# Spherical convolution block on one core: product stores, weight packets, wave buffers and the place of the group average changed

## Chip, cores and metric

The kernel runs on one core of a Trainium2 chip. The metric is the device time of one execution in microseconds (us). The input is 8 samples of 128 channels on a grid of 64 latitudes by 128 longitudes, float32, 33.6 MB; the output has the same size.

## The reference

A block of a spherical neural operator, with channels `C = 128`, cut to what matters:

```
x = x + block(groupnorm(x))                    # 32 groups of 4 channels, per sample
y  = layernorm_c(x_gn) * ln1_g + ln1_b         # over the channels of each pixel
xf = rfft(y, longitudes) ; xf = einsum(xf, legendre * quadrature)
yf = einsum('bihw,oihw->bohw', xf[:, :, :32, :32], w_r + 1j * w_i)
y  = irfft(einsum(yf, legendre)) + conv1x1(x_gn, skip_w) + skip_b
y  = gelu(y) ; z = layernorm_c(y) * ln2_g + ln2_b
block = gelu(y + conv1x1(gelu(conv1x1(z, fc1)), fc2))
```

Only 32 degrees by 32 orders of the spectrum are mixed. In a triangle (degree not below order) that is 528 pairs, each with its own complex 128 x 128 matrix: 69 MB of weights, which outweigh every other input.

## The kernel before, in words

The program is written out engine by engine, in the order in which each executes, with semaphores between them. It has three stages.

**Forward transform.** Eight samples in turn, each in eight batches `r` of eight latitudes. POOL normalizes a batch in place (`group_norm`), TensorE transposes it into PSUM (`transposes`), DVE takes its row statistics from PSUM in two halves (`row_sums`, e = 0 and 1), ACT copies each half to SBUF (`copy_half`), POOL and ACT make the layer norm's scale from the statistics of two batches (`row_variance`, `row_std`, `row_scale`), and POOL multiplies it into the table of cosines and sines (`scaled_table`). Three batches later (`LAG = 3`) TensorE makes the Fourier waves (`longitudes`). ACT copies them out of PSUM into a wave buffer `zf` (`waves_out`, L768) and sends the buffer to a scratch in DRAM (`park_waves`, L774). It has two such buffers, by the parity of the batch. `s_fo` counts the landed parks of a buffer; a copy into a buffer waits for its last park, and SP waits for all parks of a sample before it reads the scratch back turned, in runs of 512 B, one sample later (`turn_waves`, L291). From these TensorE makes the Legendre sums (`latitudes`).
SP also loads the sample after next, a quarter at a time (`load_quarter`), and the first three chunks of weights in four pieces each (`load_piece`): chunk 0 during the second sample, chunks 1 and 2 during the eighth.

The group norm of sample s+1 is made ready during sample s. DVE's statistics of its 16 blocks of 512 pixels are spread over the first six batches by the table `STATS` (`group_sums`), `group_moments` closes them after batch 5's. TensorE averages them over the groups of four channels by one small product into two columns of bank 7 (`group_average`, L513), at r = 6, between the transposes of batch 6 and the longitudes of batch 3. At the same r DVE waits for the average (`group_variance`, L935) between the two halves of its row sums, and ACT and DVE make the scale (`group_std`, `group_scale`), for which POOL waits at r = 7.

**Mixing.** 16 chunks `j` of 33 terms. A chunk's weights are 33 x 2 x 128 floats per partition, 33,792 B, in one of four slots. TensorE centres the chunk's spectra (`centre`), DVE scales them (L1023), TensorE multiplies each of the terms by its real and imaginary matrices (`product`, L595). Term t of a chunk goes to the 16 rows of PSUM that begin at 32 (t % 4), column block t // 4. ACT copies two of these row blocks to SBUF (`copy_product`, L823), DVE the other two (L1036), and ACT stores the four from there (`store_chunk`, L834) into `spec_y`, indexed by row, chunk and term; as the terms of a row block are every fourth one, each run is one term, 512 B. Two product buffers take turns: the copies of chunk j+2 wait for the stores of chunk j. The product of chunk j+2 waits for the copies of chunk j. SP reloads a slot (`load_weights`, L275) when its product is done.

```
275  sp.dma_start(wt[s], w_spec[j, :, :, :, :]).then_inc(s_wl[s], 64)
834  nc.scalar.dma_start(spec_y[:, j, q:TERMS:4, :],
```

After the last reload SP orders the inverse table (`inv_legendre`), the first sample again, and the products of the first twelve chunks, then those of the last four, with terms on partitions (`load_products`).

**Inverse.** The inverse Legendre sums (L649, `inverse_slice`, copied by DVE at L1056 and turned through a scratch), then per sample eight steps of the inverse Fourier transform, the skip convolution and the two-layer network. The first sample's four slices stand between the mixing and the steps.

Of the kernel before, what the change touches and what calls it, by code (L numbers as in the profile page):

```python
# [8 lines left out]
ACT = mybir.ActivationFunctionType  # L9
# [11 lines left out]
TERMS = MODES + 1  # L21
# [3 lines left out]
BATCHES = LAT // BATCH  # L25
TOTAL = B * BATCHES
LAG = 3
STATS = (2, 3, 3, 2, 3, 3)
SLOTS = 4
PIECES = ((0, 8), (8, 16), (16, 24), (24, TERMS))  # L30
STEP = 1024
STEPS = PIX // STEP
# [13 lines left out]
def build(nc, x, w_spec, dft, legendre, inv_legendre, inv_dft, ident, group_avg, center, one_sht,  # L46
          skip_t, fc1_t2, fc2_pad, columns, spec_x, spec_y, out):
    ctx = ExitStack()
    with ctx:
# [21 lines left out]
        dft_s = [arena[:, at + s * BATCH * COMP:at + (s + 1) * BATCH * COMP].rearrange("p (l k) -> p l k", k=COMP)  # L71
                 for s in range(2)]
        at += 2 * BATCH * COMP
        zf = [arena[:, at + s * HALF * C:at + (s + 1) * HALF * C] for s in range(2)]
        assert at + 2 * HALF * C <= SLOTS * WEIGHTS
        u = [extra[:, s * BATCH * C:(s + 1) * BATCH * C].rearrange("p (l c) -> p l c", c=C) for s in range(4)]
        c_leg = extra[:, COMP * C:COMP * C + CHUNKS * TERMS].rearrange("p (j t) -> p j t", t=TERMS)

# [103 lines left out]
        s_ua = sem("s_ua")  # L182
        s_dft = sem("s_dft")
        s_de = sem("s_de")
        s_fo = [sem(f"s_fo{s}") for s in range(2)]
        s_zh = [sem(f"s_zh{s}") for s in range(2)]
        s_leg = sem("s_leg")
        s_xe = sem("s_xe")
# [76 lines left out]
        def _(sp):  # L265
# [6 lines left out]
                sp.dma_start(wt[s][:, t0:t1, :, :], w_spec[j, :, t0:t1, :, :]).then_inc(s_wl[s], 16)  # L272

            def load_weights(j, s):
                sp.dma_start(wt[s], w_spec[j, :, :, :, :]).then_inc(s_wl[s], 64)  # L275

            def turn_waves(p, h, half, on_steps, on_drain):

                if half == 0:
                    for e in range(2):  # L280
                        sp.wait_ge(s_fo[e], 64 * (2 * p + h))
                elif on_steps:
                    sp.wait_ge(s_dft, (2 * p + h) * BATCHES + 1)
                elif on_drain:
                    sp.wait_ge(s_leg, 2 * (2 * p + h) - 2)
                src = scratch[1 - h].rearrange("(p l c) -> p l c", p=128, c=C)
                for r in range(2):
                    for e in range(2):
                        k = 64 * e + 32 * r + 16 * half
                        to = 64 * r + 32 * e  # L290
                        sp.dma_start(zh[1 - h][to:to + 32, 16 * half:16 * half + 16, :],  # L291
                                     src[k:k + 16, :, :].rearrange("k l c -> l k c")).then_inc(s_zh[half], 16)
# [10 lines left out]
            def forward(p, h, on):  # L303
                s = 2 * p + h
                for r in range(BATCHES):
# [7 lines left out]
                            sp.wait_ge(s_tb, s * BATCHES)  # L313
                            load_quarter(s + 1, 1 - h, LOADS - 1)
                    if isinstance(s, int):
                        if s == 1 and r % 2:
                            load_piece(0, 0, r // 2)
                        if s == B - 1 and 1 <= r <= 4:
                            if r == 1:
                                sp.wait_ge(s_tb, (B - 1) * BATCHES)  # L320
                            load_piece(1, 1, r - 1)
                        if s == B - 1 and r >= 5:
                            sp.wait_ge(s_tb, (B - 1) * BATCHES + 2 * (r - 5) + 2)
                            load_piece(2, 2, r - 5)
                        if s == B and r == 0:
                            sp.wait_ge(s_tb, TOTAL)
                            load_piece(2, 2, 3)
# [168 lines left out]
        def _(pe):  # L496
# [49 lines left out]
            def forward(p, h, on):  # L546
                s = 2 * p + h
                for r in range(BATCHES):
                    if on(r):
                        transposes(s * BATCHES + r, h, r)  # L550
                    average = r == 6 and on(1, True)
                    if average:
                        if on(-2, True):
                            pe.wait_ge(s_xe, 2 * s - 2)
                        group_average(s + 1, 1 - h)
# [192 lines left out]
        def _(act):  # L748
# [12 lines left out]
            def waves_out(p, h, r):  # L761

                k = r - LAG
                act.wait_ge(s_dft, (2 * p + h) * BATCHES + k + 1)
                parked = (2 * p + h) * (BATCHES // 2) + k // 2
                if not (isinstance(parked, int) and parked == 0):
                    act.wait_ge(s_fo[k % 2], 16 * parked)
                nc.scalar.activation(zf[k % 2], banks(4 + k % 2, 1), ACT.Copy).then_inc(s_de, 1)  # L768

            def park_waves(p, h, r):  # L770

                k = r - LAG
                act.wait_ge(s_de, (2 * p + h) * BATCHES + k + 1)
                nc.scalar.dma_start(scratch[h if k >= 0 else 1 - h].rearrange("(p k q) -> p k q", k=BATCHES, q=HALF * C)  # L774
                                    [:, k % BATCHES, :], zf[k % 2]).then_inc(s_fo[k % 2], 16)

            def spectra_out(y, half):

# [48 lines left out]
            def store_chunk(jj, e):  # L827
# [2 lines left out]
                act.wait_ge(s_ya, j + 1)  # L830
                act.wait_ge(s_yd, j + 1)
                for q in range(4):
                    nblk = (TERMS - q + 3) // 4
                    nc.scalar.dma_start(spec_y[:, j, q:TERMS:4, :],  # L834
                                        ys[e][32 * q:32 * q + 16, 0:nblk * C].rearrange("p (t o) -> p t o", o=C))\
                        .then_inc(s_yo[e], 16)

            for s in range(2):
                copy_product(0, s, True)
# [298 lines left out]
def tables():  # L1138
# [6 lines left out]
    one[:MODES] = fwd[0].astype(np.float64).sum(-1) * LON * scale  # L1145
    inv_legendre = np.zeros((2, 64, CHUNKS, LAT // 2, 2, 2))
    inv_dft = np.zeros((2, COMP, LON))
    for j in range(CHUNKS):
        for sel, (m, t0, terms) in enumerate(chunk_orders(j)):
            dft[:, 0, j, sel] = np.cos(2 * np.pi * m * lon / LON) * scale  # L1150
# [3 lines left out]
                legendre[:, e, :, :, j, t0:t0 + terms] = lats  # L1154
            for r in range(2):
                for e in range(2):
                    inv_legendre[r, t0:t0 + terms, j, :, e, sel] = inv[m, m:, e::2]
                wave = (np.cos, np.sin)[r](2 * np.pi * m * lon / LON) * (1.0, -1.0)[r] * (1.0 if m == 0 else 2.0)
                for h in range(2):
                    inv_dft[h, 32 * sel + 16 * r + j, :] = wave  # L1160
# [47 lines left out]
```

## Time and profile before

| | |
|---|---|
| median of 3 runs | 988.11 us (988.11 to 992.14) |
| profiled execution, its own time | 987.31 us |
| its span in the trace | 985.5 us |
| busy: PE, DVE, POOL, ACT | 764.5, 579.9, 430.8, 415.1 us |
| read from and written to DRAM | 176.03 and 71.43 MB |
| mean granted TensorE clock | 0.877 of 2.4 GHz |

The span covers the engines' work of one execution, the time has in addition what lies around it, 1.8 us here. The slices of the page are 24.6 us wide; a low digit of PE between 335 and 480 us marks the mixing stage. SP and ACT issue all transfers. The trace knows them as two queues, q1 (SP) and q10 (ACT), on the same 16 DMA engines; its packet counts hold a few records of 4 B beside the data. A share of 16 engines can pass 100%, as packets of one engine overlap a little.

### The profile page before, as it was taken

To read this page: it belongs to the slowest core of one execution; us is meant where nothing else is said; L and a number is where in the kernel's file an instruction comes from. 1 tells how busy PE (TensorE), PEld (TensorE's weight loads), DVE (VectorE), ACT (ScalarE), POOL (GpSimd) and SP (SyncE) were. 2 spreads that over 40 slices of the span, in tenths; PEclk is the share of its full clock that TensorE was granted. 3 is DMA by queue.
4 is the path that set the end of the run, shared out by engine and by line. 5 is a ranking of instruction groups with operands and counts; after the bars stand their busy time and mean duration, and the time that the engine had idled before them with its cause. 6 is when DMAs were issued, how large, how long until landed. Compare 5 with 4: busy or idle time off the path is not lost.

```text
span 985.5 us, 21087 instructions
## 1 busy us (share of the span) xinstructions
PE 764.5 (78%) x7766; PEld 530.8 (54%) x7766; DVE 579.9 (59%) x1765; ACT 415.1 (42%) x602; POOL 430.8 (44%) x423
## 2 busy tenths in 40 slices
PE   0768888898768427090656999999999999999984
PEld 0557777787667315070443556565655555565541
DVE  4997788886202133050541677776777777776663
ACT  0454445555311011020320556556565565555662
POOL 1686677777400000000000456556566565565665
PEclk9898898999756859585666999999999999999996
DMA  9589998887983969879665367666776758665532
GB/s 358 186 298 358 310 282 269 279 239 218 343 265 149 427 240 393 334 263 441 207 202 151 107 236 254 224 236 226 277 253 213 243 211 286 230 246 203 185 142 91
DMA packets 127455, 248.26 MB, mean 252 GB/s; under 512 B 7846, under 2 KB 91174, under 8 KB 115878
## 3 DMA queue, kind: packets, MB, share of 16 engines
q1 hardware_dynamic: 108710, 226.38, 65.7%
q10 hardware_dynamic: 18688, 21.11, 6.9%
q8 instruction: 37, 0.61, 0.3%
q14 instruction: 20, 0.16, 0.1%
HBM read 176.03 MB, written 71.43 MB: 251 GB/s over the span
## 4 chain that ended last, share of the span: by engine, by line
issue 28%; DMA 24%; POOL 17%; PE 15%; DVE 10%; ACT 2%; SPq 1%; ACTq 1%; POOLq 0%; DVEq 0%
POOL arena L479 15%; DMA spec_y<-extra 13%; DMA spec_x<-arena 7%; DVE ln_st L969 4%; PE ps L541 4%; PE ps L595 3%; DVE gn_st L920 3%; PE ps L525 2%; PE ps L507 2%; DMA extra<-spec_x 2%; POOL l_r L471 2%; PE ps L605 1%; DMA arena<-in_x 1%; DVE extra L1036 1%; DMA extra<-spec_y 1%
## 5 line engine op out<-in xcount | busy, mean ns | idle before, releaser
L471 POOL TENSOR_TENSOR l_r<-l_w,minus_half 128x8 f32<-128x8 f32 x64 | 105.4, 1646 | 455.9 <-DVE l_w L961 455.9
L479 POOL TENSOR_TENSOR arena<-arena 128x1024 f32<-128x1024 f32 x64 | 151.6, 2369 | 7.7 <-ACT arena L874 7.7
L852 ACT ACTIVATE arena<-ps,gn_cur 128x1024 f32<-128x1024 f32 x64 | 71.3, 1113 | 161.3 <-PE ps L670 161.3
L665 PE MATMUL ps<-arena,skip_s 128*128 128x512 f32 x256 | 124.8, 611 | 12.3 <-DMA arena<-spec_x 8.1
L969 DVE BATCH_NORM_STATS2 ln_st<-ps 128x6 f32<-128x128 f32 x512 | 108.1, 282 | 36.5 <-PE ps L507 36.4
L1063 DVE TENSOR_TENSOR arena<-ps,arena 128x1024 f32<-128x1024 f32 x64 | 78.3, 1224 | 86.1 <-PE ps L711 86.1
L1036 DVE COPY extra<-ps 16x1024 f32<-16x1024 f32 x32 | 39.2, 1226 | 137.6 <-DMA spec_y<-extra 116.2
L1075 DVE BATCH_NORM_STATS2 l_st<-ps 128x6 f32<-128x128 f32 x512 | 107.7, 283 | 7.3 <-PE ps L683 6.0
L823 ACT ACTIVATE extra<-ps 16x1152 f32<-16x1152 f32 (+1 forms) x32 | 34.1, 1067 | 172.0 <-DMA spec_y<-extra 122.5
L756 ACT ACTIVATE extra<-ps 128x512 f32<-128x512 f32 x128 | 76.2, 596 | 66.1 <-DVE ln_st L969 65.9
L605 PE MATMUL ps<-x_spec,c_center 128*128 128x264 f32 (+1 forms) x64 | 23.4, 498 | 96.6 <-DVE extra L1023 96.1
L525 PE MATMUL ps<-extra,arena 128*64 128x128 f32 x1024 | 79.4, 303 | 20.4 <-POOL arena L444 17.3
L507 PE MATMUL ps<-c_ident,arena 128*128 128x128 f32 x512 | 80.0, 307 | 13.3 <-POOL arena L419 10.3
L444 POOL TENSOR_TENSOR arena<-c_dft,ln_r 128x512 f32<-128x512 f32 x64 | 66.6, 1043 | 52.1 <-DVE ln_r L975 52.1
L670 PEld LDWEIGHTS ps<-c_idft,arena 64*128 64x128 f32 x1024 | 62.2, 187 | 50.0 <-issue 50.0
L419 POOL TENSOR_SCALAR arena<-arena,gn_ab 128x1024 f32<-128x1024 f32 x64 | 76.6, 1197 | 23.1 <-DVE gn_ab L947 23.0
L920 DVE BATCH_NORM_STATS2 gn_st<-arena 128x6 f32<-128x512 f32 x128 | 78.9, 670 | 7.7 <-DMA arena<-in_x 7.6
L525 PEld LDWEIGHTS ps<-extra,arena 128*64 128x64 f32 x1024 | 62.4, 151 | 32.9 <-POOL arena L444 20.5
L595 PE MATMUL ps<-arena,extra 128*16 128x128 f32 x2048 | 72.3, 292 | 8.1 <-issue 8.1
L507 PEld LDWEIGHTS ps<-c_ident,arena 128*128 128x128 f32 x512 | 63.7, 157 | 22.5 <-issue 11.8
L874 ACT ACTIVATE arena<-arena,c_col 128x1024 f32<-128x1024 f32 x64 | 73.2, 1144 | 6.0 <-DVE arena L1063 6.0
L670 PE MATMUL ps<-c_idft,arena 64*128 64x128 f32 x1024 | 74.5, 285 | 0.0
(70 smaller groups left out, 1127.7 us busy)
## 6 DMA issues: line engine op xcount, KB each, us to landing
arena<-in_x SPq DMA_DIRECT2D x64, 1024.0 KB, 6.0
arena<-in_w_spec SPq DMA_DIRECT2D x13, 4224.0 KB
out_dram<-arena SPq DMA_DIRECT2D x64, 512.0 KB, 3.2
spec_x<-arena ACTq DMA_DIRECT2D x64, 256.0 KB, 5.4
spec_x<-arena SPq DMA_DIRECT2D x64, 256.0 KB, 2.3
arena<-spec_x SPq DMA_DIRECT2D x32, 512.0 KB, 6.9
arena<-in_w_spec SPq DMA_DIRECT2D x9, 1024.0 KB
arena<-spec_x SPq DMA_DIRECT2D x32, 256.0 KB, 7.8
```

Source lines behind the costliest of these rows:

```text
L419: nc.gpsimd.tensor_scalar(part, part, gn_ab[h][:, 0:1], gn_ab[h][:, 1:2], ALU.mult, ALU.add)\
L471: nc.gpsimd.tensor_tensor(l2_r[i % 2][:, :], l2_w[i % 2][:, 3, :], minus_half[:, :], ALU.pow)\
L479: nc.gpsimd.tensor_tensor(ob[i % 2], r2[i % 2], xb[:, k * STEP:(k + 1) * STEP], ALU.add)\
L507: ins = nc.tensor.transpose(banks(2 * (k % 2) + e, 1)[:, q * 128:(q + 1) * 128], xa[h][:, lat * LON:(lat + 1) * LON], c_ident[:, :])
L525: ins = nc.tensor.matmul(banks(4 + k % 2, 1)[COMP * e:COMP * e + COMP, q * C:(q + 1) * C], dft_s[k % 2][:, lat, :], u[k % 4][:, lat, :], s ...
L595: ins = nc.tensor.matmul(banks(3 * e, 3)[32 * q:32 * q + 16, blk * C:(blk + 1) * C], xs[e][:, t, 8:24] if r == 0 else xs[e][:, t, 0:16], w ...
L665: nc.tensor.matmul(banks(e, 1), skip_s[:, :], lats[:, e, :, :], start=True, stop=False)
L670: ins = nc.tensor.matmul(banks(e, 1)[:, k * LON:(k + 1) * LON], z_t[rows, n * 128:(n + 1) * 128], c_idft[rows, :], start=False, stop=(k == ...
L920: ins = nc.vector.bn_stats(gn_st[h][:, 6 * at:6 * at + 6], xa[h][:, 512 * at:512 * at + 512])
L969: ins = nc.vector.bn_stats(st[:, BATCH * (k % 2) + HALF * e + q, :], banks(2 * (k % 2) + e, 1)[:, q * 128:(q + 1) * 128])
L1063: nc.vector.tensor_tensor(rr[i % 2], banks(6 if last else 2, 2), g[i % 4], ALU.add).then_inc(s_r, 1)
L1075: ins = nc.vector.bn_stats(l2_st[i % 2][:, t, :], banks(2, 2)[:, t * 128:(t + 1) * 128])
```

## The change

1. A chunk's product store puts the terms of each row block side by side (`QUARTERS`): 16 runs of 9 or 8 terms per block. The rows of the table `inv_legendre` are permuted in the same way on the host side, and no instruction is added for it.
2. The reloads of weights are split into runs of 4,224 B (`RUN`, in bytes).
3. Four wave buffers for two; `s_fo` has four semaphores.
4. Chunk 0's weight pieces are loaded in the seventh sample (s = 6) and not in the second.
5. The group average stands at r = 7, behind the transposes of batch 7 and ahead of the longitudes of batch 4; DVE's place for it stays. `STATS` is split 3, 2, 3, 3, 3, 2.

```diff
-STATS = (2, 3, 3, 2, 3, 3)
+STATS = (3, 2, 3, 3, 3, 2)
+RUN = WEIGHTS * 4 // 8
+QUARTERS = ((0, 9), (9, 17), (17, 25), (25, 33))
...
-        zf = [arena[:, at + s * HALF * C:at + (s + 1) * HALF * C] for s in range(2)]
+        zf = [arena[:, at + s * HALF * C:at + (s + 1) * HALF * C] for s in range(4)]
...
-        s_fo = [sem(f"s_fo{s}") for s in range(2)]
+        s_fo = [sem(f"s_fo{s}") for s in range(4)]
...
-                sp.dma_start(wt[s], w_spec[j, :, :, :, :]).then_inc(s_wl[s], 64)
+                sp.dma_start(wt[s], w_spec[j, :, :, :, :], max_dma_last_dim=RUN).then_inc(s_wl[s], 64)
...
-                    for e in range(2):
-                        sp.wait_ge(s_fo[e], 64 * (2 * p + h))
+                    for e in range(4):
+                        sp.wait_ge(s_fo[e], 32 * (2 * p + h))
...
-                        if s == 1 and r % 2:
+                        if s == B - 2 and r % 2:
                             load_piece(0, 0, r // 2)
...
-                    average = r == 6 and on(1, True)
-                    if average:
+                    if r == 7 and on(1, True):
...
-                parked = (2 * p + h) * (BATCHES // 2) + k // 2
+                parked = (2 * p + h) * (BATCHES // 4) + k // 4
                 if not (isinstance(parked, int) and parked == 0):
-                    act.wait_ge(s_fo[k % 2], 16 * parked)
-                nc.scalar.activation(zf[k % 2], banks(4 + k % 2, 1), ACT.Copy).then_inc(s_de, 1)
+                    act.wait_ge(s_fo[k % 4], 16 * parked)
+                nc.scalar.activation(zf[k % 4], banks(4 + k % 2, 1), ACT.Copy).then_inc(s_de, 1)
...
                 for q in range(4):
-                    nblk = (TERMS - q + 3) // 4
-                    nc.scalar.dma_start(spec_y[:, j, q:TERMS:4, :],
-                                        ys[e][32 * q:32 * q + 16, 0:nblk * C].rearrange("p (t o) -> p t o", o=C))\
-                        .then_inc(s_yo[e], 16)
+                    t0, t1 = QUARTERS[q]
+                    nc.scalar.dma_start(spec_y[:, j, t0:t1, :].rearrange("p t o -> p (t o)"),
+                                        ys[e][32 * q:32 * q + 16, 0:(t1 - t0) * C]).then_inc(s_yo[e], 16)
...
+    at = np.array([QUARTERS[t % 4][0] + t // 4 for t in range(TERMS)])
...
-                    inv_legendre[r, t0:t0 + terms, j, :, e, sel] = inv[m, m:, e::2]
+                    inv_legendre[r, at[t0:t0 + terms], j, :, e, sel] = inv[m, m:, e::2]
```

TensorE at the end of the first sample's code, before: transposes are `ps<-c_ident,arena`, longitudes `ps<-extra,arena`, the average is the product with `c_gavg`.

```order
L507 MATMUL ps<-c_ident,arena 128x128 x8
L513 MATMUL ps<-gn_mv,c_gavg 128x2
L525 MATMUL ps<-extra,arena 64x128 x8
L507 MATMUL ps<-c_ident,arena 128x128 x8
L525 MATMUL ps<-extra,arena 64x128 x8
```

And with the change (every line of this part stands two lines further down):

```order
L509 MATMUL ps<-c_ident,arena 128x128 x8
L527 MATMUL ps<-extra,arena 64x128 x8
L509 MATMUL ps<-c_ident,arena 128x128 x8
L515 MATMUL ps<-gn_mv,c_gavg 128x2
L527 MATMUL ps<-extra,arena 64x128 x8
```

The average has moved behind one set of longitudes and one set of transposes.

ACT's store of one chunk in the mixing loop, before and with the change:

```order
L834 ISA [waits s_yd,s_ya]
L834 DMA spec_y<-extra 16x9x128
L834 ISA
L834 DMA spec_y<-extra 16x8x128
L834 ISA
L834 DMA spec_y<-extra 16x8x128
```

```order
L835 ISA [waits s_yd,s_ya]
L835 DMA spec_y<-extra 16x1152
L835 ISA
L835 DMA spec_y<-extra 16x1024
L835 ISA
L835 DMA spec_y<-extra 16x1024
```

The four transfers stay four (the fourth row block is like the third), and each partition's 9 or 8 runs have become one.

## Rows read from the trace of the kernel before

**Rows 1.** Waits by engine, mixing stage (us in total, times, longest us)
```profile
ACT extra L823 <- DMA spec_y<-extra: 122.5, 4, 39.1
DVE extra L1036 <- DMA spec_y<-extra: 116.2, 4, 37.5
```

**Rows 2.** Windows (busy us of PE, PEld, DVE, ACT, POOL; granted clock; DMA share; GB/s)
```profile
78.90:111.00 32.10, 27.66 (x324) 24.21 (x322) 25.03 (x92) 15.72 (x32) 21.26 (x34) 0.89 0.97 328
111.00:143.00 32.00, 27.91 (x325) 24.38 (x325) 25.32 (x92) 15.49 (x31) 22.01 (x38) 0.89 0.97 296
143.00:174.10 31.10, 27.55 (x324) 23.97 (x322) 24.86 (x92) 15.79 (x32) 23.14 (x39) 0.89 0.91 300
...
203.10:231.30 28.20, 24.56 (x324) 21.43 (x322) 25.12 (x92) 15.35 (x31) 21.92 (x37) 1.00 0.81 222
...
314.60:358.00 43.40, 15.69 (x408) 13.10 (x408) 7.46 (x10) 4.24 (x4) 0.00 (x0) 0.75 0.98 410
358.00:370.60 12.60, 7.09 (x137) 5.62 (x138) 7.68 (x11) 4.37 (x5) 0.00 (x0) 0.64 0.31 53
```

**Rows 3.** Timeline, one round of mixing (start us, us, what, idle before and its releaser)
```profile
314.61 18.34 SPq L275 DMA_DIRECT2D arena<-in_w_spec  x4
...
317.13 1.95 ACTq L834 DMA_DIRECT2D spec_y<-extra  x4
...
322.25 2.63 ACTq L834 DMA_DIRECT2D spec_y<-extra  x4
...
359.50 2.15 ACT L823 ACTIVATE extra<-ps 16x1152 f32<-16x1152 f32 x2 [37.66 <-DMA spec_y<-extra]
```

**Rows 4.** DMA queues, 320 to 356 us (packets, MB, share of 16 engines)
```profile
q1 hardware_dynamic: 502, 15.34, 99.2%
q10 hardware_dynamic: 488, 0.23, 2.2%
```

**Rows 5.** DMA queues: weights 336 to 350, x loads 21 to 23, output 953 to 955
```profile
q1 hardware_dynamic: 208, 5.95, 98.4%
...
q1 hardware_dynamic: 110, 0.84, 100.4%
...
q1 hardware_dynamic: 144, 0.52, 64.6%
```

**Rows 6.** Timeline, DMA issues of SP and ACT in the eighth sample
```profile
246.77 8.83 SPq L291 DMA_DIRECT2D arena<-spec_x  x4
...
249.39 0.33 ACTq L774 DMA_DIRECT2D spec_x<-arena  x1
```

**Rows 7.** DMA queues, 253.3 to 254.1 us
```profile
q1 hardware_dynamic: 33, 0.29, 86.9%
q10 hardware_dynamic: 30, 0.06, 19.9%
```

**Rows 8.** Timeline, end of mixing and inverse prologue
```profile
499.05 1.92 PE L595 MATMUL ps<-arena,extra 128*16 128x128 f32 x43 [2.27 <-issue]
...
502.90 3.78 PE L649 MATMUL ps<-extra 33*128 33x128 f32 x32 [1.93 <-DVE extra L1036]
...
513.33 2.08 PE L649 MATMUL ps<-extra 33*128 33x128 f32 x16 [4.11 <-DMA extra<-spec_y]
515.45 1.23 DVE L1056 COPY arena<-ps 128x1024 f32<-128x1024 f32 x1 [4.97 <-PE ps L649]
```

**Rows 9.** Waits by engine, forward transform, 23.7 to 285 us
```profile
ACT arena L768 <- DMA spec_x<-arena: 43.8, 20, 7.6
...
PE ps L513 <- DVE gn_mv L930: 9.9, 7, 2.7
```

**Rows 10.** Timeline, a wave copy of ACT in the tail
```profile
268.86 0.60 ACT L768 ACTIVATE arena<-ps 128x512 f32<-128x512 f32 x1 [7.63 <-DMA spec_x<-arena]
```

**Rows 11.** Timeline, the group average of the seventh sample
```profile
223.58 1.20 POOL L419 TENSOR_SCALAR arena<-arena,gn_ab 128x1024 f32<-128x1024 f32 x1
...
225.11 0.35 PE L513 MATMUL ps<-gn_mv,c_gavg 128*128 128x2 f32 x2 [1.05 <-DVE gn_mv L930]
...
225.68 0.14 DVE L935 COPY gn_av<-ps 128x2 f32<-128x2 f32 x1
```

More of the change, by code:

```diff
@@ L73, in build @@
         at += 2 * BATCH * COMP
-        zf = [arena[:, at + s * HALF * C:at + (s + 1) * HALF * C] for s in range(2)]
-        assert at + 2 * HALF * C <= SLOTS * WEIGHTS
+        zf = [arena[:, at + s * HALF * C:at + (s + 1) * HALF * C] for s in range(4)]
+        assert at + 4 * HALF * C <= SLOTS * WEIGHTS
         u = [extra[:, s * BATCH * C:(s + 1) * BATCH * C].rearrange("p (l c) -> p l c", c=C) for s in range(4)]
@@ L774, in park_waves @@
                 nc.scalar.dma_start(scratch[h if k >= 0 else 1 - h].rearrange("(p k q) -> p k q", k=BATCHES, q=HALF * C)
-                                    [:, k % BATCHES, :], zf[k % 2]).then_inc(s_fo[k % 2], 16)
+                                    [:, k % BATCHES, :], zf[k % 4]).then_inc(s_fo[k % 4], 16)
             def spectra_out(y, half):
```

## The prediction

> **What bounds the kernel now.** I read the page's slices first, then windows cut where the work changes. They set the stages: forward transform until 285, its last spectra until 303, mixing until 501, a short inverse prologue until 523, then 462 us of samples in which nothing is edited. In the engines' waits of the mixing stage [rows 1] the copies of products on ACT stand still for 122.5 us, four times, for the store of an earlier product; DVE's copies wait beside them. TensorE waits because DVE does. The windows [rows 2] show why this costs: 43.4 us at 410 GB/s and 98% DMA share, in which four chunks of weights arrive, then 12.6 us at 53 GB/s. This pair comes again from 370.6, and the burst a third time from 428. The engines cannot copy, so TensorE cannot mix, so no slot comes free, so no weights are ordered. Mixing is a DMA stage that leaves its DMA engines idle for a fifth of the time.
>
> The timeline [rows 3] shows one round: the store issued at 317.13, the copy that waits for its buffer until 359.50, after 37.66 us idle. Why the store is so late is in the packets [rows 4]: in 36 us under load the weight queue moved 15.34 MB, which is 454 packets of 33.8 KB, and the store queue 0.23 MB, some 450 packets of 512 B. That is one for one. A chunk's store has (9+8+8+8) x 16 = 528 packets, 33 on each DMA engine. One 33.8 KB packet takes 98.4% of 14 us x 16 over 5.95 MB, 1.25 us [rows 5]. 33 x 1.28 = 42 us: the store lands when four chunks of weights have.
>
> **The mixing part, step by step.** (1) The store of a chunk becomes 4 transfers of 16 runs of 4.1 to 4.6 KB, 4 packets per engine, and each weight packet before which it stands becomes 4.2 KB. The price of such a packet: the 128 packets of 4.1 KB of an output store take 64.6% of 2 us x 16, 0.161 us each [rows 5]; 8.2 KB take 0.315 us by 21 to 23 us (100.4% x 32 us over 102). So 4.2 KB: 0.166 us. In turn with weights the store moves in 4 x 0.34 = 1.4 us. Its start lags: a park of waves issued on ACT's queue at 249.39 had moved nothing until 253.3 [rows 6, 7]. I add 5 us of lag, 2 us of issue and 1.5 of landing: about 10 us. The buffer is wanted two chunks later. Early that is 10 us (the first four chunks are loaded and mix 5.1 us apart), later 22 us. The copies' waits vanish, all but a few us.
>
> (2) Then only DMA limits: a chunk has 64 weight packets per engine, 64 x 0.166 = 10.6 us instead of 8 x 1.25 = 10.0, plus 0.7 us of store. Splitting the weights so costs 0.6 us a chunk, 7 us in all; this is counted in the sum. Loads start as before at 314.61 [rows 3]: 12 x 11.3 = 136 us, so the last lands about 450. TensorE needs 5.1 us per chunk (stores issued at 317.13 and 322.25 [rows 3]), and even twice that is under 11.3; slots come free while three loads still queue. The last product is short: 453 instead of 501.0 (499.05 + 1.92 [rows 8]).
>
> (3) Not all of these 48 us stay. Behind the weights in the same queue stand the inverse table (1 MB) and the first sample (4 MB): 640 packets of 8.2 KB, 40 x 0.315 = 12.6 us, until 463. Before, the pause at the end of the stage hid both. The reload of twelve products is behind them: 466. From the first inverse slice (502.90) to the fourth it took until 513.33, of which 4.11 us was a wait for a reload that falls away; with the fourth slice and its copy 6.3 + 2.1 + 1.2 = 9.6 us: 476 against 515.45 + 1.23 = 516.7 [rows 8]. **Mixing and prologue: -41 us.** The bounds: -46 if packets overlap (the bursts ran above 100% share at times) and the first sample is not in the way; -25 if the store's lag of 5 us is paid for each of its four transfers, 20 us, over the 10 us of the first chunks and near the 22 us of the later.
>
> The permutation of rows of the product scratch is undone in the inverse table, with the same sizes: nothing. Two more wave buffers take unused columns: nothing.
>
> The Trainium skill (HBM and fabric figures in "DMA: Bandwidth & Descriptors", section Specifications) puts the limit of HBM per core at about 358 GB/s; by it a chunk of 4.33 MB and its store would take 12.9 us and the stage end 19 us later than my sum. The 410 GB/s of [rows 2], held for 43 us, say no.
>
> **The forward part.** (4) Four wave buffers for two: ACT's wave copies wait 43.8 us in 20 waits for a park [rows 9], the longest 7.63 us at 268.86 [rows 10]. A park's buffer is then wanted four batches (14 us) later instead of two (7 us), 7 us more than now, and only one wait was longer: nearly all go. Yet ACT is rarely what ends last here: the seventh sample (203.1 to 231.3) takes 28.2 us at clock 1.00 and DMA share 0.81, the third to fifth 32.1 to 31.1 at clock 0.89 and share 0.97 to 0.91 [rows 2]. The three are 10.6 us over it together. (5) The first chunk's weights (4.3 MB, 10.6 us of DMA) leave the second sample and go to the seventh, where no next-but-one sample is loaded. The free 19% of 28.2 us there hold half of it; the rest runs into the eighth sample, where weights come anyway: cost 0, up to 5 if it delays the tail, within the bounds of (7). For (4) and (5) together I take **-7** of the 10.6, since part of it is clock that other idle time brings: bounds 0 and -11.
>
> (6) The group average. TensorE idles 9.9 us in 7 waits for it [rows 9]; the move fills that with longitudes and the last transposes. But DVE waits for the average between its two half batches, and nothing of that moved. In the seventh sample it got the average at 225.68, 0.57 us after TensorE began it [rows 11]. Now the last transposes stand ahead: they need POOL's normalized batch, ready at 223.58 + 1.20 = 224.8, and take 1.1: DVE goes on at 226.5 or later, 0.8 to 1 us more than now; with it the next scaled table, the longitudes that need it and the next sample's first transposes come later, 7 times. DVE is the fullest engine of that sample (25.12 of 28.2 us), so little absorbs it. For it speaks that the granted clock is 0.89 in samples with TensorE's idle times and 1.00 in one with short ones; an idle time less may save a fall to 1.2 GHz. **+5**; bounds +10 and, by the 9.9 us of waits, -10. The statistics split 3,2,3,3,3,2 gives the average 0.62 us earlier, which is lost in the wait for the transposes.
>
> (7) The tail, 255.7 to 285.5: waits of copies, up to 7.6 us, drag the last parks, the longest from 261.2 to 268.86 [rows 10], and DMA is then partly idle. Without them the last spectra are turned as soon as the queued weight pieces are down. **-6**: the 7.63 us less what those pieces still take, bounds -2 and -9 (the next waits too). The load of chunk 3 follows, and is needed only after three chunks are mixed.
>
> Forward sum -7 + 5 - 6 = **-8**. In all -41 - 8 = **-49 us**: the profiled execution, span 985.5, time 987.31, would read 938. The median before is 988.11, 0.8 above that execution; I stay with 938.
>
> **Rivals.** *The average costs more than the buffers bring* (15%): +10 in (6), nothing in (4), -2 in (7): forward +8, total 954. For it: DVE's load. Against: half clock in four samples.
> *The forward stage runs clean* (17%): every sample like the seventh, -11, average -4, tail -9, mixing -42: about 921. For it: the waits named above are the only long ones. Against: the fullest engine is DVE.
> *Stores are partly late* (10%): the lag of each transfer adds up, mixing -25, forward -8: 954.
> *The store still lands with the weights* (5%), the rival that is slower. A store must wait until the weight queue's backlog is written or drained. It would be 256 packets per engine, where it is 32. It decides when a store takes over 28 us (two chunks of 14 us, the pace now). Then the bursts stay as they are, 12 chunks x 0.6 us longer, +7, and with the average's +8 not repaid 987 becomes 1002. Against it: while SP's queue stood (four issues, 8.83 us from 246.77 [rows 6]), the packets of a park from ACT ran one for one with its own, 30 to 33 in 0.8 us [rows 7].
> The Trainium skill ("DMA: Bandwidth & Descriptors", section "Queues, rings and completion order") says that an engine takes turns between queues by packets of some 9 to 17 descriptors, 64 at most. A weight load has 64 per engine: by that rule each of the four store transfers could wait 10.6 us, 42 in all, which is this rival. The one for one of [rows 4] and [rows 7], where SP's transfers had 8 and 32 descriptors per engine, disagrees with it.
>
> **How the numbers follow.** The forecast itself has 53%. Its own bounds are 928 to 948; the clean rival and what lies beyond reaches 920, the two dear ones 957. I leave out the slower rival and the ends of the others, some 15 to 20%: 920 to 957. About 0.5% (5 us) can be told from no change. Slower by more: the slower rival without luck, 4%; within 0.5%: the same with a forward gain, 2%; faster 94%.
>
> **What would show it.** Right: in the changed profile no copy of products waits over 3 us for a store; the window from 315 to 445 (shifted by the forward gain) has one even DMA share over 95%, near 400 GB/s; mixing's last product ends some 137 us after the first reload's issue; the store lands within 12 us; the first inverse slice then waits for its products behind the first sample; no wave copy waits for a park; DVE waits about 1.5 us for TensorE's average in each sample; the last park comes near 268 or soon after. Wrong: bursts and pauses still there (the slower rival); a chunk period near 13 us or more; samples of 32 us still (then it was not the buffers); or samples at 28 with no DVE wait (I priced the average wrongly).

## The result and the profile after

The changed kernel takes 965.29 us (median of 4, 962.92 to 966.77), the kernel before beside it 988.11: a ratio of 0.9757 with an interval of [0.9725, 0.9790]. The forecast was 938 with a range of 920 to 957: the sign was right, the size was not, and the time lies outside the range by 8 us. The profiled execution took 966.77 us over a span of 965.0.

The span is 20.5 us shorter. Cut where the stages begin, this splits into two parts of opposite sign. The stage from TensorE's first `centre` to its first skip product of the inverse steps took 220.5 us (302.98 to 523.5) and takes 181.4 (322.42 to 503.86), **-39.1 us**. The forward stage ended at 302.98 and ends at 322.42, **+19.4 us**. The rest is within 1 us. The forecast had -41 and -8.

The mixing stage first. Waits by engine from 300 to 500 us, beside [rows 1]:

```profile
ACT extra L824 <- PE ps L596: 123.0, 16, 13.4
DVE extra L1036 <- PE ps L596: 90.6, 16, 9.9
...
PE ps L596 <- DMA arena<-in_w_spec: 45.8, 11, 6.7
```

No copy of a product waits for a store; the copies now wait for TensorE, TensorE for weights, and the weights for nothing but the DMA engines. The DMA view from 345 to 460 us, the line of GB/s, then queues and issues (count, KB each, median us to landing):

```profile
GB/s 421 413 419 416 421 413 419 414 422 419 421 419 417 423 418 417 423 422 417 422 419 420 422 423 423 419 423 422 425 417 423 420 422 420 413 420 424 413 422 419
...
q1 hardware_dynamic: 10772, 44.76, 94.8%
q10 hardware_dynamic: 1576, 3.36, 7.5%
...
spec_y<-extra ACTq DMA_DIRECT2D x36, 64.0 KB, 4.6
```

The bursts and pauses of [rows 2] have become one flat line. In a view of the store's line alone:

```profile
DMA to landing us min/median/max: 4.4/4.6/6.9
```

The same line of the kernel before read 1.9, 4.6 and 42.1. The end of the stage, in a timeline (compare [rows 8]):

```profile
471.59 3.92 PE L596 MATMUL ps<-arena,extra 128*16 128x128 f32 x68 [4.82 <-DMA arena<-in_w_spec]
...
488.53 7.20 PE L650 MATMUL ps<-extra 33*128 33x128 f32 x64 [13.02 <-DMA extra<-spec_y]
...
495.77 1.23 DVE L1056 COPY arena<-ps 128x1024 f32<-128x1024 f32 x1 [0.48 <-PE ps L650]
```

The last product ends at 475.5, 141.7 us after the first reload of weights was issued at 333.9, and the first inverse slice then waits 13 us for products that are queued behind the first sample.

Now the forward stage. Windows of the changed kernel, its third to seventh samples, and a cut of the end of the sixth and seventh (columns as in [rows 2]):

```profile
82.30:117.80 35.50, 31.23 (x325) 27.71 (x323) 25.66 (x92) 15.62 (x31) 21.93 (x36) 0.79 0.87 273
117.80:150.30 32.50, 28.23 (x324) 24.98 (x322) 25.79 (x92) 15.50 (x31) 21.73 (x36) 0.87 0.77 217
150.30:185.80 35.50, 31.23 (x325) 27.61 (x323) 25.67 (x92) 15.62 (x31) 22.14 (x37) 0.79 0.87 276
185.80:218.20 32.40, 28.13 (x324) 24.82 (x322) 25.86 (x92) 15.51 (x31) 21.55 (x36) 0.87 0.77 229
218.20:251.70 33.50, 30.17 (x325) 26.71 (x324) 25.87 (x92) 15.62 (x31) 22.34 (x37) 0.81 0.84 275
```
```profile
191.50:215.40 23.90, 19.63 (x267) 17.32 (x266) 21.30 (x77) 12.55 (x26) 16.47 (x28) 1.00 0.90 258
215.40:222.20 6.80, 6.80 (x55) 6.11 (x54) 2.96 (x12) 1.92 (x5) 3.78 (x8) 0.50 1.01 414
```

DVE, ACT and POOL do the same work as before in each sample, at a lower share. TensorE's busy time has grown from 24.6 us in the sample at full clock to 28 and 31: the clock falls to 1.2 GHz around the end of every sample. The waits by engine, from 23 to 300 us (compare [rows 9]):

```profile
POOL arena L446 <- DVE ln_r L975: 72.5, 32, 6.5
...
PE ps L527 <- POOL arena L446: 28.7, 21, 2.8
...
DVE gn_av L935 <- PE ps L515: 11.3, 7, 3.9
```

ACT's waits for a park and TensorE's waits for `gn_mv` are gone, both as forecast. DVE's wait for the average is new. Its 11.3 us are five waits of 0.5 to 1.0 us and two of 3.9 us; the two stand in the samples of 35 us, where the clock had fallen already and the last transposes took twice their time. POOL waited 52.1 us for `ln_r` before, now 72.5; TensorE 17.3 us for POOL's table, now 28.7, the longest 2.8 instead of 1.3. The timeline of the sixth sample's end shows one such chain (beside [rows 11]):

```profile
209.56 0.88 DVE L969 BATCH_NORM_STATS2 ln_st<-ps 128x6 f32<-128x128 f32 x4
...
209.94 1.09 PE L509 MATMUL ps<-c_ident,arena 128*128 128x128 f32 x8
...
210.87 0.28 PE L515 MATMUL ps<-gn_mv,c_gavg 128*128 128x2 f32 x2
...
211.19 0.16 DVE L935 COPY gn_av<-ps 128x2 f32<-128x2 f32 x1 [0.75 <-PE ps L515]
...
211.71 0.88 DVE L969 BATCH_NORM_STATS2 ln_st<-ps 128x6 f32<-128x128 f32 x4
...
212.50 0.23 DVE L975 RECIPROCAL ln_r<-ln_std 128x16 f32<-128x16 f32 x1
...
212.90 1.04 POOL L446 TENSOR_TENSOR arena<-c_dft,ln_r 128x512 f32<-128x512 f32 x1 [3.27 <-DVE ln_r L975]
...
214.00 1.09 PE L527 MATMUL ps<-extra,arena 128*64 128x128 f32 x16 [2.85 <-POOL arena L446]
215.02 3.29 PE L543 MATMUL ps<-extra,arena 64*128 64x17 f32 x32
218.24 1.97 PE L509 MATMUL ps<-c_ident,arena 128*128 128x128 f32 x8
```

The reader should follow it backwards. TensorE's longitudes wait 2.85 us for POOL's scaled table, the table for a reciprocal on DVE, the reciprocal stands behind the second half of the row sums, and those behind the average, which TensorE does only after all eight transposes of the last batch. Then the clock falls: transposes that took 1.09 us take 1.97.

### The profile page after: what moved, and what is told of

The parts are those of the page before. It is cut to its first block, busy times and chain, and to the rows that moved or that the text cites. A ratio compares the mean times of both kernels' runs of the same rounds, so it can differ in the third digit from the quotient of the medians.

```text
span 965.0 us, 21093 instructions
## 1 busy us (share of the span) xinstructions
PE 789.3 (82%) x7766; PEld 553.6 (57%) x7766; DVE 585.1 (61%) x1765; ACT 416.6 (43%) x602; POOL 431.2 (45%) x423
## 4 chain that ended last, share of the span: by engine, by line
issue 28%; PE 24%; POOL 19%; DMA 10%; DVE 10%; SPq 8%; POOLq 1%; ACT 0%; DVEq 0%; ACTq 0%
POOL arena L481 15%; PE ps L543 7%; PE ps L527 6%; PE ps L509 5%; SPq L277 5%; DVE ln_st L969 5%; DMA arena<-in_w_spec 4%; DMA extra<-spec_y 3%; DVE gn_st L920 3%; PE ps L596 3%; POOL arena L446 2%; POOL l_r L473 2%; DMA spec_x<-arena 1%; DMA arena<-in_x 1%; PE ps L650 1%
## 5 line engine op out<-in xcount | busy, mean ns | idle before, releaser
L596 PE MATMUL ps<-arena,extra 128*16 128x128 f32 x2048 | 83.6, 326 | 48.9 <-DMA arena<-in_w_spec 45.8
L527 PE MATMUL ps<-extra,arena 128*64 128x128 f32 x1024 | 85.0, 319 | 28.7 <-POOL arena L446 28.7
L596 PEld LDWEIGHTS ps<-arena,extra 128*16 128x16 f32 x2048 | 70.3, 116 | 64.2 <-DMA arena<-in_w_spec 46.8
L446 POOL TENSOR_TENSOR arena<-c_dft,ln_r 128x512 f32<-128x512 f32 x64 | 66.7, 1043 | 73.8 <-DVE ln_r L975 72.5
L509 PE MATMUL ps<-c_ident,arena 128*128 128x128 f32 x512 | 87.2, 326 | 13.6 <-POOL arena L421 13.3
L1036 DVE COPY extra<-ps 16x1024 f32<-16x1024 f32 x32 | 39.2, 1226 | 90.8 <-PE ps L596 90.6
L527 PEld LDWEIGHTS ps<-extra,arena 128*64 128x64 f32 x1024 | 67.4, 160 | 41.8 <-POOL arena L446 33.2
L509 PEld LDWEIGHTS ps<-c_ident,arena 128*128 128x128 f32 x512 | 69.5, 168 | 23.1 <-issue 11.5
```

The lines of the kernel that those rows point to most:

```text
L446: nc.gpsimd.tensor_tensor(dft_s[e], c_dft[:, :].unsqueeze(1).broadcast_to([128, BATCH, COMP]), scale.unsqueeze(2).broadcast_to([128, BATCH ...
L509: ins = nc.tensor.transpose(banks(2 * (k % 2) + e, 1)[:, q * 128:(q + 1) * 128], xa[h][:, lat * LON:(lat + 1) * LON], c_ident[:, :])
L527: ins = nc.tensor.matmul(banks(4 + k % 2, 1)[COMP * e:COMP * e + COMP, q * C:(q + 1) * C], dft_s[k % 2][:, lat, :], u[k % 4][:, lat, :], s ...
L596: ins = nc.tensor.matmul(banks(3 * e, 3)[32 * q:32 * q + 16, blk * C:(blk + 1) * C], xs[e][:, t, 8:24] if r == 0 else xs[e][:, t, 0:16], w ...
```

## The experiments

All times are medians, with the ratio to the kernel before on the same chip (987.79 to 989.11 there). Lengths of samples are from one first transpose to the next. The last column is the time that the granted clock stood at 1.2 GHz, first between 23 and 285 us, then in samples 3 to 7 alone; the three before it are instants and lengths. All four are of the one profiled execution of each kernel.

| kernel | us | ratio | mixing starts | mixing and prologue | samples 3 to 7 | 1.2 GHz |
|---|---|---|---|---|---|---|
| before | 988.11 | 1 | 303.0 | 220.5 | 32.1 31.9 31.1 29.0 28.2 | 61, 24 |
| changed | 965.29 | 0.9757 [0.9725, 0.9790] | 322.4 | 181.4 | 35.5 32.6 35.4 32.5 33.4 | 92, 60 |
| e1 average back | 943.94 | 0.9522 [0.9463, 0.9582] | 300.4 | 180.9 | 28.9 28.9 30.9 30.9 30.8 | 65, 25 |
| e2 and split back | 941.22 | 0.9499 [0.9440, 0.9558] | 296.3 | 180.6 | 29.0 31.0 30.2 28.5 30.2 | 56, 21 |
| e3 average alone | 1006.81 | 1.0162 [1.0099, 1.0225] | 319.4 | 221.3 | 32.4 33.8 34.0 33.9 31.9 | 92, 57 |
| e4 mixing alone | 945.54 | 0.9530 [0.9464, 0.9595] | 301.0 | 181.3 | 31.4 29.3 31.0 30.1 29.2 | 71, 27 |
| e5 e2, weights whole | 938.89 | 0.9522 [0.9477, 0.9567] | 297.4 | 177.2 | 30.4 29.0 29.4 30.4 28.8 | 72, 24 |
| e6 e2, short stores | 943.02 | 0.9538 [0.9503, 0.9574] | 303.6 | 182.3 | 28.8 31.0 31.0 31.0 30.7 | 66, 29 |
| e7 DVE's wait moved too | 938.64 | 0.9512 [0.9475, 0.9548] | 291.8 | 180.9 | 28.5 28.0 28.0 28.2 28.4 | 57, 6 |
| e8 idle transposes | 954.50 | 0.9672 [0.9622, 0.9722] | 305.2 | 181.1 | 30.9 29.7 32.5 31.2 30.2 | 57, 25 |
| e9 e7, weights whole | 935.50 | 0.9466 [0.9418, 0.9515] | 295.1 | 178.3 | 28.1 28.0 30.0 29.6 28.0 | 49, 14 |
| e10 e7, two wave buffers | 946.69 | 0.9595 [0.9547, 0.9642] | 301.0 | 180.8 | 29.6 30.2 28.6 28.0 31.1 | 65, 18 |
| e11 e7, pieces early | 939.33 | 0.9517 [0.9473, 0.9561] | 294.8 | 180.9 | 30.0 31.8 28.6 28.0 27.7 | 67, 16 |
| e12 e9, products first | 935.28 | 0.9475 [0.9424, 0.9525] | 298.8 | 173.6 | 30.2 28.1 30.5 30.0 28.0 | 75, 31 |

The start of mixing scatters from one execution to the next. Kernels with the same code up to there started it at 296.3, 297.4 and 303.6 us (e2, e5, e6) and at 291.8, 295.1 and 298.8 (e7, e9, e12). A difference of under some 7 us between two such starts says nothing by itself. The length of mixing and prologue repeats to within 1 us: 180.6 to 181.4 in the eight kernels that have long runs, split weights and SP's old order.

**Which part costs the forward stage its time.** e1 is the changed kernel with the average at its old place; e2 has the old split of the statistics as well.

```diff
-                    if r == 7 and on(1, True):
+                    if r == 6 and on(1, True):
...
-STATS = (3, 2, 3, 3, 3, 2)
+STATS = (2, 3, 3, 2, 3, 3)
```

> The changed kernel with the group average back at r = 6, all else kept. Theory A (the average's place costs the forward stage: DVE waits for it behind the last transposes, TensorE then idles near 3 us in one piece and its clock falls over the sample's end): mixing starts near 295 us instead of 322, the samples take 28 to 30 us instead of 31.5 to 35.5, time 938 to 942. Rival B (the moved weights or the four wave buffers slow the samples): samples stay at 32 us or more, time 955 or more.

> As e1, with the old split of the statistics (2,3,3,2,3,3) too. Theory A: the split matters by the one 0.62 us block that TensorE's wait for the average gets longer, up to 5 us over seven samples: 940 to 945. If the split matters more than the place, e1 stays near 965 and this one falls.

e1 gives back 21 us, all of it in the forward stage (22.0 us there), though its samples and its time came out a little above what was expected. The split brings 2.7 us more by the medians, which the two intervals don't tell from nothing.

e3 is the kernel before with that one edit the other way, e4 the kernel before with parts 1 and 2 of the change (long runs, weights in 4.2 KB).

> The kernel before with the average alone at r = 7 (split, buffers, stores as before). Theory A: slower by 20 to 28 us, 1008 to 1016, samples of 32 to 35 us. Rival B: within 5 us of 988, since what slows the samples is then not there.

> The kernel before with the long-run stores and the 4.2 KB weight packets alone. Theory: mixing and prologue shorten by 41 us and the forward stage is that of before: 945 to 949. If stores and forward stage interact, another number.

Alone, the average's new place makes the kernel slower by 17.7 us (20 to 28 were expected), 16.4 of them before mixing, with the same fall of the clock: the loss doesn't come from the buffers, the pieces or the mixing. The mixing edit alone takes 43.6 us off, of which its stage accounts for 39.2. So the whole change is worth 20 us less than one part of it. In e3's waits by engine the new wait is:

```profile
DVE gn_av L934 <- PE ps L513: 4.7, 7, 1.1
```

That is only 0.7 us a sample, while the samples grew by up to 4.9 us: DVE's wait alone does not account for the cost. What hangs on it has to be asked.

**The two halves of the mixing edit.** From e2, e5 takes away the splitting of the weights, e6 puts the stores back to runs of 512 B.

```diff
-                sp.dma_start(wt[s], w_spec[j, :, :, :, :], max_dma_last_dim=RUN).then_inc(s_wl[s], 64)
+                sp.dma_start(wt[s], w_spec[j, :, :, :, :]).then_inc(s_wl[s], 64)
```

> e2 (average and split of the statistics back) with the weight reloads unsplit again, 33.8 KB packets; the long-run stores stay. By the one for one rule a store has 4 packets per engine, 4 x 1.43 = 5.7 us behind weights and some 5 us of lag: about 12 us, inside the 22 us of the later chunks, 2 us too late for the first. So the stores alone would free the stage, and a chunk takes 10.0 + 0.7 instead of 10.6 + 0.7: mixing and prologue 174 to 178 us instead of 181, time 934 to 938. Rival: the long packets still hold the stores up, 14 us a chunk, 960 or more.

> e2 with the stores in runs of 512 B again; the 4.2 KB weight packets stay. One for one: 33 x (0.166 + 0.03) = 6.5 us and the lag, about 12 us a store: again inside 22 us. Mixing and prologue 182 to 186 us, time 942 to 946. Rival: turns are not by single packets and the store needs long runs, 960 or more.

Either half alone is enough. With whole packets of 33.8 KB, four packets per engine of a store wait for some four turns of 1.25 us: the median store landed after 11.3 us, where it is 4.6 in the changed kernel. e5's copies do wait, but not long enough to keep a slot from its reload, so its stage is even 3.4 us shorter than e2's. A packet of 33.8 KB takes less than its eight parts, 1.25 us where they take 1.31. By the time of the whole kernel the two don't differ (ratios 0.9522 and 0.9499, intervals overlapping). Waits by engine, 295 to 480 us, of e5:

```profile
ACT extra L824 <- DMA spec_y<-extra: 100.6, 13, 9.7
DVE extra L1036 <- DMA spec_y<-extra: 79.3, 13, 8.2
```

Before, four waits of up to 39 us made 122.5 us in [rows 1], and without them the stage is 39 us shorter; here thirteen of up to 9.7 make 100.6, and the stage is no longer for them. A sum of waits is not a price: what counts is whether the one that ends last reaches the resource that bounds the stage. With short runs and split weights, 33 turns of 0.17 and 0.03 us are 6 us, the median store landed after 8.3 us, and e6's copies wait little:

```profile
ACT extra L824 <- DMA spec_y<-extra: 22.6, 4, 7.7
```

**What in the average's place costs.** Two theories were left: the chain through DVE (its wait holds the second half of the row sums, the reciprocal, the table and the longitudes), and the clock (TensorE's idle time gathers into one piece, after which it falls). e7 keeps TensorE's new order and moves DVE's and ACT's part behind the work that others wait for:

```diff
-                    if r == 6 and on(1, True):
-                        group_variance(s + 1, 1 - h)
                     if on(r):
                         row_sums(n, r, 1)
                     if r % 2 == 0 and on(r - 2):
                         row_scale(s * (BATCHES // 2) + r // 2 - 1, (r // 2 - 1) % 2)
+                    if r == 6 and on(1, True):
+                        group_variance(s + 1, 1 - h)
...
-                    if r == 6 and on(1, True):
-                        group_std(s + 1, 1 - h)
                     if on(r):
                         copy_half(n, r, 1)
+                    if r == 6 and on(1, True):
+                        group_std(s + 1, 1 - h)
```

e8 leaves DVE's wait where it was and adds, behind the average, nine transposes into a bank that is free then and whose content nobody reads, so that TensorE idles less:

```diff
+                    if r == 7 and on(1, True):
+                        pe.wait_ge(s_de, s * BATCHES + 3)
+                        for _ in range(FILL):
+                            nc.tensor.transpose(banks(4, 1)[:, 0:128], c_gavg[:, :], c_ident[:, :])
```

> The changed kernel (average at r = 7, its split) with DVE's wait for the average and the variance moved behind the second half of the row sums and the row scale of r = 6, and ACT's square root behind its second copy. Theory A (DVE held between its halves is what costs): the scaled table and the longitudes are in time, samples of 28 to 30 us, time 936 to 942. If not the wait but TensorE's order costs, it stays near 965.

> The changed kernel with nine idle transposes of 128 columns (2.5 us, into a free bank, read by nobody) on TensorE behind the average, where it now stands still for 2.8 us. They shift no other work. If the loss is mostly the clock that falls after that idle time (10 us at half clock around a sample's end), samples shrink by 2 to 3 us and the time falls to 945 to 952; if it is the longer chain through DVE, the time stays within 4 us of 965.

e8 gains 10.8 us by the medians (8 by the ratios), less than was expected if the loss were mostly clock and more than if it were all chain. Its stretch from the last transposes to the longitudes stays as long as in the changed kernel (4.06 us), so the chain is untouched, and its samples of 30 to 32.5 us stay 2 to 4 above e7's. The clock has to be counted over samples 3 to 7 alone, because 285 us falls at a different point of each kernel's tail. Windows of these five samples, of the changed kernel, e8 and e12:

```profile
82.30:251.70 169.40, 148.98 (x1613) 131.83 (x1611) 128.85 (x460) 77.86 (x155) 109.70 (x180) 0.82 0.83 255
```
```profile
79.70:234.20 154.50, 137.96 (x1658) 121.59 (x1656) 128.79 (x460) 77.46 (x156) 110.31 (x181) 0.92 0.89 277
```
```profile
79.70:226.50 146.80, 135.56 (x1612) 119.20 (x1610) 127.51 (x460) 75.88 (x154) 108.52 (x176) 0.89 0.93 287
```

With the same chain, e8 has 35 us less at 1.2 GHz than the changed kernel (25 for 60, where the kernel before has 24), and the five samples are 14.9 us shorter: that is the clock's part. e12, whose forward code is e7's and mends the chain, spent more time at 1.2 GHz than e8 (31 us), and yet its five samples are 7.7 us shorter (the three kernels with that code have 141.0, 143.6 and 146.8 us): that is the chain. How the 26.7 us between the changed kernel and e7 divide is less sure. About 11 went with the clock in e8. The other 16 hold the chain and some more clock, as e7 has 6 us at 1.2 GHz in these samples for e8's 25; the same code had 14 and 31 in e9 and e12.

In e7 the row sums stand in one piece, and the wait for the average is no longer among DVE's waits; the same place of a sample, in its timeline:

```profile
185.16 1.67 DVE L969 BATCH_NORM_STATS2 ln_st<-ps 128x6 f32<-128x128 f32 x8
185.54 1.09 PE L509 MATMUL ps<-c_ident,arena 128*128 128x128 f32 x8
...
186.47 0.28 PE L515 MATMUL ps<-gn_mv,c_gavg 128*128 128x2 f32 x2
...
186.75 0.23 DVE L975 RECIPROCAL ln_r<-ln_std 128x16 f32<-128x16 f32 x1
186.90 0.09 DVE L935 COPY gn_av<-ps 128x2 f32<-128x2 f32 x1
...
187.14 1.04 POOL L446 TENSOR_TENSOR arena<-c_dft,ln_r 128x512 f32<-128x512 f32 x1 [1.92 <-DVE ln_r L975]
...
188.24 1.09 PE L527 MATMUL ps<-extra,arena 128*64 128x128 f32 x16 [1.49 <-POOL arena L446]
```

From the last transposes to the longitudes it is 2.70 us instead of 4.06, 1.36 less; seven times that is 9.5. The clock in e7's windows, from the third sample into the sixth:

```profile
81.60:190.90 109.30, 95.50 (x1272) 84.07 (x1270) 98.45 (x361) 59.56 (x122) 85.88 (x140) 1.00 0.96 305
```

**The rest of the forward part, and a better version.** On e7: e9 loads the weights whole, e10 has two wave buffers, e11 loads chunk 0's pieces in the second sample, and e12 is e9 with SP's order at the end of mixing changed, so that the products come ahead of the first sample:

```diff
+            for e in range(2):
+                sp.wait_ge(s_yo[e], 64 * (CHUNKS - SLOTS) // 2)
+            load_products(0, 0, CHUNKS - SLOTS, s_yt0)
             sp.wait_ge(s_mix, j + 1)
             for k in range(LOADS):
                 sp.dma_start(xb[:, k * LOAD:(k + 1) * LOAD], xv[0, :, k * LOAD:(k + 1) * LOAD]).then_inc(s_xb[k], 16)
-            for e in range(2):
-                sp.wait_ge(s_yo[e], 64 * (CHUNKS - SLOTS) // 2)
-            load_products(0, 0, CHUNKS - SLOTS, s_yt0)
```

> e7 (average at r = 7, DVE's wait behind its row sums) with the weight packets unsplit as in e5. The two gains lie in different stages and add up: forward as in e7 (mixing starts near 292), mixing and prologue 177 us: 933 to 936.

> e7 with two wave buffers again. Theory A: without DVE's wait and the clock's falls the samples are at 28 us, and ACT's waits for parks (some 40 us in 20 waits, most off the path) show only in the tail and in samples with loads: mixing starts 4 to 8 us later, 942 to 947. Rival: the buffers never mattered, 937 to 940.

> e7 with chunk 0's weight pieces in the second sample again. With four buffers a busier DMA in samples 2 and 3 costs nothing, and the eighth sample's tail has 2 to 5 us less to carry: 936 to 940. Rival: the early pieces delay the samples' loads, 942 or more.

> e9 with the reload of the first twelve chunks' products ordered ahead of the first sample's reload. In the changed kernel the inverse slices stand 13 us behind that sample; here the first three slices run while it loads, and the fourth follows right behind it: 5 to 7 us less than e9, 927 to 930. Rival: the sample's own landing sets the end, then within 2 us of e9.

Two buffers cost e10 8.1 us against e7, and 7.4 against e11, which ran on the same chip (944.6 to 948.2 there, 938.9 to 939.6 in e11). The waits for a park are back:

```profile
ACT arena L769 <- DMA spec_x<-arena: 42.2, 22, 4.1
```

The place of the pieces (e11) makes 0.7 us, which can't be told from nothing. e9 is 3.1 us below e7, with overlapping intervals; its stage is 2.6 us shorter. In e12 the first slices start earlier, after a wait of 3.34 us for DMA where e9's is 13.24 (both lines are from the timelines, e9's first):

```profile
457.98 7.20 PE L650 MATMUL ps<-extra 33*128 33x128 f32 x64 [13.24 <-DMA extra<-spec_y]
```
```profile
450.57 5.49 PE L650 MATMUL ps<-extra 33*128 33x128 f32 x48 [3.34 <-DMA extra<-spec_y]
...
462.24 2.08 PE L650 MATMUL ps<-extra 33*128 33x128 f32 x16 [6.18 <-DMA extra<-spec_y]
```

Its stage is 4.7 us shorter, but the time is e9's, and not the 927 to 930 that were expected. In the profiled execution mixing started 3.7 us later, in a stage whose code the edit doesn't touch. The starts of kernels with equal code scatter by as much, but the medians of four executions agree as well, so where the 4.7 us went stays open. e9 and e12, at 935.5 and 935.3, are the fastest versions found, 30 us below the changed kernel.

## Why the prediction was wrong, step by step

**Steps 1 and 2 held in their mechanism.** The store's landing was put at about 10 us and took 4.4 to 6.9, so it was priced too high, which cost the sum nothing. The packet of 4.2 KB was put at 0.166 us and its median is 0.164. The chunk period of 11.3 us was right: 12 of them are 136, the last chunk's product began 137.7 us after the first reload was issued, and it ended after 141.7, where 138 was worked out. The cost of splitting the weights, 7 us in the sum, was about 3 (e5 against e2 3.4, e9 against e7 2.6).

How the two queues take turns shows in single packets. Of the kernel before, 454 packets of 33.8 KB began between 320 and 356 us, and 439 of them did so within 5 ns of the end of a packet of the store's queue: the engines took one packet of either queue in turn. The rule of the Trainium skill ("DMA: Bandwidth & Descriptors", section "Queues, rings and completion order") is that an engine drains some 9 to 17 descriptors, 64 at most, from one queue before it changes to the other. The trace of the kernel before disagrees with it. At the 64, each of a store's four transfers could stand behind 10.5 us of split weights, an estimate from that page's figure and the packet's 0.164 us; the whole store landed in 4.4 to 6.9. (These landings alone would leave turns of 9 to 17 open.) The limit of about 358 GB/s for a core's HBM, half of a stack's rate, in the Trainium skill ("DMA: Bandwidth & Descriptors", section Specifications) didn't hold the stage either: it ran at about 420.

**Step 3 held.** Mixing and prologue were put at -41 and came out at -39.1; the wait of the first slice behind the first sample was foreseen, and e12 shows it is made by SP's order.

**Step 6 failed**, and with it the forecast. The cost of the average's place was put at +5 with +10 as the bound. It is 16.4 us of forward stage alone (e3), 22.0 within the changed kernel (e1). One part of the mechanism was named rightly: DVE waits between its half batches, and the table, the longitudes and the next transposes come later. Two things were missing. The delay was read as DVE's wait alone, 0.8 to 1 us, and five of the seven waits are of that size; but the whole second half, its reciprocal and the table wait too, and there are 1.36 us between e7 and the changed kernel at that place, 9.5 by seven such samples. And the clock was entered on the wrong side. I argued that one idle time less may save a fall; in fact TensorE's idle time moved to one place ahead of the longitudes and reached 2.85 us there, after which the clock fell at the end of each sample. The time at 1.2 GHz rose from 61 to 92 us, in samples 3 to 7 from 24 to 60, and e8 prices that at about 11. The bound of +10 had nothing in it for a clock that the same profile showed to vary between 0.89 and 1.00. The rival "the average costs more than the buffers bring" had the direction right, and its 954 was too low by 11 for the same reason.

**Steps 4 and 5.** For the buffers and the pieces together I took -7. While the average stands at its old place, they bring 4.7 us before mixing starts (e4 against e2; 4.3 by the medians, intervals overlapping), which can't be told from nothing; once the chain is mended, the buffers bring 8.1 (e10 against e7; 7.4 against e11). The pieces count for nothing in it (e11). The waits for a park went altogether, as said. The split of the statistics was put at nothing.

**Step 7 missed as well.** The tail was put at -6. From the first transposes of the eighth sample to `centre` it took 71.7 us and takes 70.7, -1.0. The last park did come earlier, 36.1 us into the eighth sample (287.79) where it was 45.5 (276.81). But then TensorE waits longer for the spectra; its timeline, before and changed:

```profile
285.58 7.00 PE L541 MATMUL ps<-extra 64*128 64x17 f32 x64 [5.14 <-DMA extra<-spec_x]
```
```profile
305.02 7.00 PE L543 MATMUL ps<-extra 64*128 64x17 f32 x64 [14.09 <-DMA extra<-spec_x]
```

The window before it, of the changed kernel:

```profile
276.10:304.90 28.80, 14.27 (x202) 13.38 (x200) 2.37 (x12) 6.18 (x12) 5.17 (x9) 0.69 0.96 303
```

The DMA engines are full there, with the weight pieces until 295.5 us and the parks between them. The last park was issued at 287.79 and SP's turned reads, which wait for it, at 297.75; before, these were 276.81 and 278.87. So what the earlier copies gave was lost again in the landing of the last park beside the pieces. I had subtracted something for them, and they took nearly all. This is read from the traces; no run takes the pieces away.

Taken together, by the starts of mixing in the table: from before to e4 -2.0 us, in code that is the same up to there; buffers and pieces -4.7 (e2); the split +4.1 (e1); the average +22.0. That is the +19.4. As such starts scatter by some 7 us, only the +22.0 is clear of chance, and the other three are a way to write the sum. Against the forecast of -8, step 6 is 17.0 of the 27.4 us missed, steps 4, 5 and 7 together (-13 forecast, -6.7 with the unexplained 2.0) are 6.3, and the split 4.1, of which the times of e1 and e2 confirm no more than 2.7.

## What to carry to other kernels

Where a change moves the producer of a small value later, look at the engine that takes it in program order: what stands behind its wait is delayed too, and the consumer has to move by as much; here this one move was worth 27 us by the medians. On a path where TensorE's clock already varies between samples, a term that makes one idle time longer needs a price for the clock, from rows at both levels, and a wide upper bound. And where one queue's small store stands packet by packet behind another's long ones, shortening either kind of packet can be enough, as it was here (e5, e6); what one of the two leaves of the wait has to be smaller than the slack before the buffer is wanted.

## What was unexpected of the hardware

An idle time of under 3 us per sample of some 32 us was followed by 7 to 10 us at 1.2 GHz at the end of nearly every sample; e7, whose longest wait for the table is 1.7 us, kept 2.4 GHz for 109 us in one piece, though e9 and e12, with the same forward code, did not (14 and 31 us at 1.2 GHz in samples 3 to 7). Nine idle transposes in each sample brought the changed kernel's clock back to that of the kernel before. One core moved 420 GB/s in the mean over 115 us, its slices between 413 and 425. The engines took turns between the two queues by single packets, of 512 B and of 33.8 KB. And a packet of 33.8 KB, 1.25 us, is cheaper than the eight of 4.2 KB that replace it, 1.31 us, though a store beside it waits longer.
